# Finer waits at three hand-overs from VectorE to TensorE in an eight-layer graph and feed-forward kernel

**Trace summary.** How to read it: one execution, slowest core, us unless ns; L and a number is a source line. 1 busy time by engine, 2 the same in 40 slices (tenths; PEclk the granted TensorE clock), 3 DMA queues, 4 the chain that set the end, 5 groups by cost and what they waited for, 6 DMA issues and landing times.

```text
span 2108.4 us, 24823 instructions
## 1 busy us (share of the span) xinstructions
PE 1863.9 (88%) x8429; PEld 1341.6 (64%) x8429; DVE 1436.9 (68%) x2214; ACT 1027.3 (49%) x1582; POOL 207.6 (10%) x138
## 2 busy tenths in 40 slices
PE   7999758778859999999999999987697769999998
PEld 6999523545547777777777777766496635555553
DVE  6878547794357989898889888984543775344252
ACT  3233226322116888888878878872242213334241
POOL 1788800000000000000000000000000000000000
PEclk9999879989779999999999999998799878999999
DMA  9644233202017999999999999983032116999997
GB/s 371 150 107 115 1 112 120 80 0 78 19 40 278 353 368 346 372 352 369 354 341 364 358 352 341 368 329 130 21 120 91 81 60 231 402 378 402 363 372 293
DMA packets 104622, 494.55 MB, mean 235 GB/s; under 512 B 26760, under 2 KB 29704, under 8 KB 60256
## 3 DMA queue, kind: packets, MB, share of 16 engines
q1 hardware_dynamic: 85600, 481.64, 59.8%
q0 software_dynamic: 17504, 11.66, 3.9%
q10 hardware_dynamic: 1440, 0.23, 0.1%
HBM read 477.73 MB, written 15.75 MB: 234 GB/s over the span
## 4 chain that ended last, share of the span: by engine, by line
PE 57%; DMA 16%; DVE 14%; issue 6%; ACT 4%; POOL 3%; ACTq 0%; SPq 0%; POOLq 0%; DVEq 0%
PE bank L350 12%; PE bank L351 12%; PE bank L352 12%; PE bank L2208 7%; DMA raw<-in_c_fc 6%; DMA edge_tab<-vals,cell 4%; DVE w_lo L345 3%; POOL edge_tab L671 3%; DMA raw<-in_w_up 3%; PE bank L1971 2%; ACT w_hi L340 2%; PE bank L2016 2%; DMA raw<-in_c_proj 1%; DVE w_lo L487 1%; PE bank L1758 1%
## 5 line engine op out<-in xcount | busy, mean ns | idle before, releaser
L345 DVE TENSOR_TENSOR w_lo<-raw,w_hi 128x1024 fp32r<-128x1024 f32 x616 | 724.7, 1222 | 188.4 <-ACT w_hi L340 175.6
L340 ACT ACTIVATE w_hi<-raw 128x1024 fp32r<-128x1024 f32 x612 | 626.0, 1054 | 387.4 <-PE bank L352 336.7
L350 PE MATMUL bank<-w_hi,hid_hi 128*120 128x512 f32 x512 | 211.2, 413 | 7.9 <-DVE w_lo L345 7.0
L350 PE MATMUL bank<-w_hi,xe_hi 128*120 128x512 f32 x512 | 205.3, 401 | 7.9 <-DVE w_lo L345 5.2
L351 PE MATMUL bank<-w_lo,xe_hi 128*120 128x512 f32 x512 | 202.3, 395 | 0.0
L352 PE MATMUL bank<-w_hi,xe_lo 128*120 128x512 f32 x512 | 202.2, 395 | 0.0
L351 PE MATMUL bank<-w_lo,hid_hi 128*120 128x512 f32 x512 | 201.9, 394 | 0.0
L352 PE MATMUL bank<-w_hi,hid_lo 128*120 128x512 f32 x512 | 201.9, 394 | 0.0
L487 DVE TENSOR_TENSOR w_lo<-raw,w_hi 128x1024 fp32r<-128x1024 f32 (+1 forms) x92 | 98.7, 1098 | 129.1 <-ACT w_hi L482 129.1
L671 POOL DMA_INDIRECT edge_tab<-vals,cell x99 | 170.4, 1721 | 86.7 <-DVE vals L1153 43.2
L2208 PE MATMUL bank<-raw,act_sb 128*64 128x512 f32 (+1 forms) x704 | 162.6, 615 | 12.0 <-DVE x_res L1538 10.6
(11 more groups left out here) (366 smaller groups left out, 2817.2 us busy)
## 6 DMA issues: line engine op xcount, KB each, us to landing
raw<-in_c_fc SPq DMA_DIRECT2D x128, 1024.0 KB, 6.2
raw<-in_c_proj SPq DMA_DIRECT2D x128, 1024.0 KB, 7.0
raw<-in_w_down SPq DMA_DIRECT2D x80, 1024.0 KB, 9.2
raw<-in_w_up SPq DMA_DIRECT2D x40, 1024.0 KB, 10.4
raw<-in_w SPq DMA_DIRECT2D x10, 1024.0 KB, 5.2
edge_tab<-zero_tab SPq DMA_DIRECT2D x3, 1729.5 KB, 22.8
tab<-edge_tab SPq DMA_DIRECT2D x9, 576.0 KB, 8.3
raw<-in_wq SPq DMA_DIRECT2D x4, 1024.0 KB, 12.0
```

What stands on the lines that cost most here:

```text
L340: act.activation(w_hi[u % SPL][:], raw[n % RAW][:, u % 2, :], ACT.Copy).then_inc(hi_done, 1)
L345: dve.tensor_tensor(w_lo[u % SPL][:, 0:w], raw[(u // 2) % RAW][:, u % 2, 0:w], w_hi[u % SPL][:, 0:w].bitcast(F32), ALU.subtract).then_inc( ...
L350: pe.matmul(o, lh, rh, start=start, stop=False)
```

**Timings so far.**

| what | value |
|---|---|
| median of 3 runs | 2109.74 us (2106.18 to 2113.78) |
| the profiled execution | 2110.2 us, span 2108.4 us |
| TensorE matmul busy | 1863.9 us, 88% of the span |
| VectorE busy | 1436.9 us, 68% |
| ScalarE busy | 1027.3 us, 49% |
| mean granted TensorE clock | 0.939 |
| chain that ended last, by engine | PE 57%, DMA 16%, DVE 14%, issue 6%, ACT 4% |

**Reference program.**

```python
def _L1_gnn_ref(emotions_feat, W1, b1, Wg, bg, row, col):
    x1 = emotions_feat @ W1 + b1                     # 384 x 512
    ...
    gnn = x1
    for k in range(Wg.shape[0]):                     # 4 rounds
        Wi, Wj = (Wg[k, :h], Wg[k, h:])
        alpha = jnp.tanh(gnn[col] @ Wi + gnn[row] @ Wj + bg[k])
        msg = norm[:, None] * alpha * gnn[row]
        gnn = gnn + jax.ops.segment_sum(msg, col, num_segments=n)
    return jnp.concatenate([x1, gnn], axis=1)

def _L2_gnn_ref(x, edge_index, W, b):
    h = jnp.einsum('nd,od->no', x, W) + b            # stage w2
    ...
    msg = norm[:, None] * h[col]
    return jax.ops.segment_sum(msg, row, num_segments=num_nodes)

def _L2_ffn_ref(x, W_r, W_k, W_v, mu_r, mu_k):
    ...
    r = jax.nn.sigmoid(jnp.einsum('btc,dc->btd', xr, W_r))     # stage wr
    k = jnp.einsum('btc,dc->btd', xk, W_k)                     # stage wkk
    k_act = jnp.square(jax.nn.relu(k))
    return r * jnp.einsum('btc,dc->btd', k_act, W_v)           # stage wvv
```

**Modification.** At wvv the wait for all of wkk is replaced by `ready="wkk"`: ahead of its unit j of the first half, TensorE waits for max(2j + 2, 3) evicted tiles of wkk. At the second aggregation the wait for all of w2 becomes a wait for three tiles ahead of the first half and for six ahead of the second. In the gated layer the twelve transposes of `gnn` are put in the order of its tiles, each tile's four after a wait for that tile alone, and they go to banks 4 to 7 instead of 0 to 3, from where ScalarE reads them.

```diff
         for kt in range(HALF // P):
             act.wait_ge(sem("gnn_t_pe"), kt + 1)
-            act.activation(gnn_t[:, kt, :], bank[kt][:, 0:N], ACT.Copy).then_inc(sem("gnn_t_act"), 1)
+            act.activation(gnn_t[:, kt, :], bank[4 + kt][:, 0:N], ACT.Copy).then_inc(sem("gnn_t_act"), 1)
...
         n_stage("w1", pair_hi[0], pair_lo[0], None, halves=1)
-        pe.wait_ge(dve_evac, DVE_EVAC.after("w1"))
         Q = 2 * ROUNDS
-        for kt in range(HALF // P):
-            for nt in range(NT):
-                ins = pe.transpose(bank[kt][:, nt * P:(nt + 1) * P], gnn[:, nt, kt * P:(kt + 1) * P], ident[:])
-            ins.then_inc(sem("gnn_t_pe"), 1)
+        for nt in range(NT):
+            pe.wait_ge(dve_evac, DVE_EVAC.after("w1", nt + 1))
+            for kt in range(HALF // P):
+                ins = pe.transpose(bank[4 + kt][:, nt * P:(nt + 1) * P], gnn[:, nt, kt * P:(kt + 1) * P], ident[:])
+                if nt == NT - 1:
+                    ins.then_inc(sem("gnn_t_pe"), 1)
...
         n_stage("w2", pair_hi[0], pair_lo[0], None, ready="t4")
-        pe.wait_ge(dve_evac, DVE_EVAC.after("w2"))
         for h in range(2):
+            pe.wait_ge(dve_evac, DVE_EVAC.after("w2", NT * (h + 1)))
             for nt in range(NT):
...
-        pe.wait_ge(dve_evac, DVE_EVAC.after("wkk"))
-        n_stage("wvv", pair_hi[2], pair_lo[2], None)
+        n_stage("wvv", pair_hi[2], pair_lo[2], None, ready="wkk")
```

**Effect.** New time over old: 0.9893, so faster.

| | median us | runs | span of the profiled execution |
|---|---|---|---|
| before, beside the change | 2111.76 | 4 (2106.18 to 2117.55) | 2108.4 us |
| after | 2088.99 | 4 (2082.36 to 2096.87) | 2095.1 us |

The ratio after to before is 0.9893, with a 95% interval of 0.9847 to 0.994: faster by 0.6 to 1.5%, 13 to 32 us. The forecast of 2092 us lies inside.

A forecast was written before the change was run, and what follows sets the result against it. TensorE was taken to set the pace around three places, standing still at each while VectorE finishes an eviction. Savings of 11.0, 6.1 and about 0.4 us make 17.5 of 2109.74 us: predicted 2092 us, range 2086 to 2100.

The forecast's parts named there:

- At the value projection the whole wait goes, with 2.1 us of slow start: 11.0 us: Value projection: TensorE's 8.9 us wait for the last squared ReLU piece goes, plus 2.1 us of slow clock; 11.0 us.
- At the second aggregation 4.26 us of wait and 1.8 of slow start go: 6.1 us: Second aggregation: the first half runs during the 4.26 us wait, and 1.8 us of slow start goes too; 6.1 us.
- At the turned input eight of twelve transposes are hidden under the evictions: 0.4 us: Turned input: transposes start after the first of three evictions, hiding eight of twelve; copies still need the last tile; 0.4 us.
- Later stages just start earlier: Behind the three places, on a chain running through TensorE: later stages only start earlier, so the 17.5 us is kept.
- The feared way to no gain: Last layer: weight loads starting at moments TensorE does not set eat the gain, near 2109 us; chance of the same 0.06.

**Why the prediction was right.**

The main cause of the gain: TensorE no longer stands still for 8.9 us ahead of the value projection and for 4.26 us ahead of the second aggregation, and no longer starts at half its clock behind those waits. Counted between instructions that both kernels have, the stretch of the value projection (wvv) fell from 44.91 to 33.46 us, that of the aggregation from 20.33 to 14.30: 17.5 us together, of 2109.74.

- *At the value projection the whole wait goes, with 2.1 us of slow start: 11.0 us.* Right. With the finer wait put in at the value projection alone the kernel took 2097.03 us against 2109.61 (ratio 0.9895 to 0.9949), and the stretch was 11.45 us shorter. The first two weight units (128 x 1024 values each) read only tiles that were evicted long before; while they ran, the other four tiles came, and TensorE was busy for all of the 9.00 us up to the last of them. With the wait kept but filled with matmuls whose results nobody reads, the stretch was 2.1 us shorter: that is the clock's share. The granted clock is 0.50 (1.2 GHz) behind a wait of 8.9 us in which TensorE did nothing and 1.00 (2.4 GHz) where it was kept busy, with the same loads of about 260 GB/s in both. The Trainium skill, "TensorE: Matmul & The Clock Gate", Part 1, says the same: the clock goes by how busy TensorE has been of late, and is half of the full one after idleness; the trace agrees here.
- *At the second aggregation 4.26 us of wait and 1.8 of slow start go: 6.1 us.* Right in the sum: 6.03 us between the traces of before and after, and with the finer wait at the aggregation alone the same 14.30 us. The split was a little off: with the wait kept but filled with unread matmuls the stretch was 1.5 us shorter, not 1.8, so that about 4.5 belong to the wait, and that the two differences cancel is luck. The slow start also varied more than the prediction knew. In two other kernels whose aggregation is as before, the stretch took 21.79 and 21.67 us, since the clock stayed low longer. There the edit is worth up to 7.5 us.
- *At the turned input eight of twelve transposes are hidden under the evictions: 0.4 us.* Right in size, though the prediction showed no working for the 0.4, and nothing of it is to be seen in the two traces of before and after (2.79 us from the third eviction to the next matmuls before, 2.84 after): TensorE's clock was 0.50 throughout the transposes in the one after, and 1.00 for the first 0.8 us of them in the one before. Where it was 0.50 throughout in both, the distance fell from 3.46 to 2.84 us, by 0.6, with about half of the transposes hidden (an estimate). With the edit to the turned input alone eight were hidden, at a clock of 1.00, and the distance was 2.29 us; against some 2.77 us that is 0.5, in part the clock's. To the end of the layer 0.3 and 0.6 us of it are left.
- *Later stages just start earlier.* Right. The stretch behind wvv took 52.98 us before and after, the last layer 416.4 and 415.0. The feared way to no gain, that the last layer's loads begin at moments which TensorE does not set, did not come: with the finer wait at the value projection alone that layer took 420.0 us, but with only the turned input changed, and both long waits as before, also 419.9.
- *2092 us.* The median was 2088.99, 22.8 us under its neighbours, where the stretches give 17.5, and the turned input 0.3 to 0.6 besides. The interval (13 to 32 us) holds both. The rest is not shown to be the change's: four runs of the kernel after spread over 14.5 us, 22 of the kernel before over 24.5, and the stretch with the expert layer, which no edit changes by more than 0.6 us, took between 944.6 and 955.0 us in the six traces. Against the median of those 22, 2109.61, the gain is 20.6 us.

**What to carry to other kernels.**

When an engine waits for a count, ask which part of what is counted its next instructions read and which buffers they write; if what they need was finished long ago, the wait is worth its whole length as long as the work moved into it lasts until the rest is ready (here two weight units of about 4.2 us each, over a wait of 8.9 us in which the missing tiles come one by one). Behind a wait of several microseconds on TensorE look at the granted clock too: here the slow start added about 2 us to a wait of 8.9, and 1.5 to 3 to one of 4.3. A gain under one per cent is read from stretches between the same instructions in both traces, since whole runs scatter by as much.

**What the runs showed of the hardware.**

How long the clock stayed low behind a wait was not the same from one execution to the next. Behind the same wait of 4.26 us, the aggregation's first matmuls ran at a mean granted clock of 0.65 over 4.28 us in the kernel before, and of 0.64 over 8.4 us and 0.63 over 7.8 us in two others, which cost the stretch 1.4 us more. Split between the levels 0.50 and 1.00, these means make about 3.0, 6.0 and 5.8 us at the lower one (estimates). The windows, of the kernel before, of the one with the finer wait at the value projection alone and of the one with the turned input alone:

```profile
1477.92:1482.20 4.28, 4.28 (x7) 2.00 (x8) 0.00 (x0) 0.00 (x0) 0.00 (x0) 0.65 0.45 184
```

```profile
1476.60:1485.00 8.40, 8.36 (x13) 3.63 (x14) 0.75 (x1) 0.00 (x0) 0.00 (x0) 0.64 0.26 106
```

```profile
1469.20:1477.00 7.80, 7.80 (x12) 3.42 (x13) 0.75 (x1) 0.00 (x0) 0.00 (x0) 0.63 0.28 116
```

Nor was the clock low at once behind an equal wait. At the turned input TensorE also stood still for 4.26 us, and in three kernels (the one before, the finer wait at the value projection alone, the waits filled) the transposes behind it began at a granted clock of 1.00, which fell to 0.50 some 0.8 us later, while TensorE was at work; in the kernel with the aggregation's edit alone it was 0.50 from the first transpose on. So a pair of traces can differ here by the clock alone, 2.73 to 2.79 us against 3.46, by more than the edit brings.
